# Waits moved onto GpSimd's indirect transfers, and SyncE's last waits nested, in an attention and expert kernel

**Profiler page.** The page is one execution under the profiler, slowest core; times in us unless marked ns, Lnnn a source line. Parts: engine busy times, 40 slices in busy tenths (PEclk is TensorE's granted clock), DMA queues, the critical chain, the costliest instruction groups (busy, mean ns, idle before and its releaser), DMA issues.

```text
span 83.0 us, 2134 instructions
## 1 busy us (share of the span) xinstructions
PE 68.0 (82%) x558; PEld 62.8 (76%) x559; DVE 57.0 (69%) x260; ACT 51.6 (62%) x163; POOL 46.7 (56%) x68
## 2 busy tenths in 40 slices
PE   4994858759996956999999999999999999977000
PEld 4972438658972934999999999999999999966000
DVE  2285796974036652934999998999888885788810
ACT  0643729601026399439989999999999968884100
POOL 6960419601877877877874877734334444234550
PEclk9999999995557998589999999999999999999985
DMA  0996999991794356256746556535255300100110
GB/s 8 298 292 191 304 295 296 342 419 40 225 267 147 67 119 234 67 111 137 190 159 175 175 174 170 185 123 141 77 173 154 130 30 2 42 32 32 38 34 1
DMA packets 8413, 12.65 MB, mean 152 GB/s; under 512 B 1295, under 2 KB 3986, under 8 KB 8400
## 3 DMA queue, kind: packets, MB, share of 16 engines
q1 hardware_dynamic: 5984, 9.59, 36.1%
q0 software_dynamic: 1216, 2.38, 12.4%
q10 hardware_dynamic: 1200, 0.53, 2.3%
HBM read 10.32 MB, written 2.36 MB: 153 GB/s over the span
## 4 chain that ended last, share of the span: by engine, by line
PE 63%; DVE 13%; DMA 7%; ACT 6%; issue 4%; POOL 2%; ACTq 1%; DVEq 0%; POOLq 0%
PE bank L1001 20%; PE bank L1019 19%; DMA xe<-in_L_attn_x_dram 7%; PE bank L993 3%; PE bank L1010 3%; PE bank L899 2%; PE bank L1012 2%; PE bank L1011 2%; PE bank L938 2%; PE bank L950 2%; ACT th L765 1%; PE bank L947 1%; ACT gs L756 1%; DVE in_slot L522 1%; POOL out_dram L387 1%
## 5 line engine op out<-in xcount | busy, mean ns | idle before, releaser
L387 POOL DMA_INDIRECT out_dram<-xg,to_row x19 | 18.8, 991 | 18.0 <-DVE xg L648 15.3
L756 ACT ACTIVATE gs<-bank,b1t 128x128 f32<-128x128 f32 x76 | 23.1, 368 | 6.3 <-PE bank L1019 6.1
L380 POOL DMA_INDIRECT xg<-token_rows,from_row x19 | 18.3, 965 | 10.0 <-issue 5.5
L1001 PE MATMUL bank<-xTs,w1r 128*128 128x128 f32 x152 | 21.0, 284 | 0.3 <-DVE xTs L595 0.3
L1019 PE MATMUL bank<-w2s,gs 128*128 x152 | 20.6, 280 | 0.0
L1001 PEld LDWEIGHTS bank<-xTs,w1r 128*128 128x128 f32 x152 | 19.2, 199 | 0.6 <-DVE xTs L595 0.5
L1019 PEld LDWEIGHTS bank<-w2s,gs 128*128 128x128 f32 x152 | 19.2, 197 | 0.0
L765 ACT ACTIVATE th<-zs,xg 128x128 f32<-128x128 f32 x19 | 7.7, 404 | 2.4 <-DVE zs L626 2.3
L741 ACT ACTIVATE xns<-xg 128x128 f32<-128x128 f32 x16 | 7.9, 501 | 0.3 <-issue 0.3
L620 DVE SCALAR_TENSOR_TENSOR sg<-bank,xg,sg 128x128 f32<-128x128 f32 x19 | 6.5, 345 | 1.5 <-ACT sg L747 1.4
L1010 PE MATMUL bank<-mat_hi,xT_hi 128*128 128x256 f32 x19 | 6.9, 366 | 0.6 <-DVE sg L620 0.6
(11 more groups left out here) (157 smaller groups left out, 105.5 us busy)
## 6 DMA issues: line engine op xcount, KB each, us to landing
w1r<-in_L_ffn_W_dram SPq DMA_DIRECT2D x19, 256.0 KB, 2.9
token_rows<-xe SPq DMA_DIRECT2D x2, 544.0 KB, 4.2
xe<-in_L_attn_x_dram SPq DMA_DIRECT2D x2, 256.0 KB, 3.5
xe<-in_L_attn_x_dram ACTq DMA_DIRECT2D x2, 256.0 KB, 4.9
b2s<-in_L_ffn_b_dram SPq DMA_DIRECT2D x1, 512.0 KB, 5.7
xg<-token_rows,from_row POOLq DMA_INDIRECT x19, 3.3
out_dram<-xg,to_row POOLq DMA_INDIRECT x19, 2.4
wqkv<-in_L_attn_w_qkv_dram SPq DMA_DIRECT2D x1, 192.0 KB
```

Of the source, the lines that this page charges most:

```text
L380: g.indirect_dma_start(xg[:, k, :], None, rows, At(ap=from_row[:, k:k + 1], axis=0)).then_inc(row_in[k % FLIGHT], 16)
L387: g.indirect_dma_start(out_v, At(ap=to_row[:, k:k + 1], axis=0), xg[:, k, 0:P], None, bounds_check=T - 1, oob_is_err=False).then_inc(resul ...
L756: last = a.activation(gs[odd][:, c * P:(c + 1) * P], hT_ps[odd][:, c * P:(c + 1) * P], ACT.Gelu, bias=b1t[:, c, k:k + 1])
L1001: last = t.matmul(hT_ps[odd][:, c * P:(c + 1) * P], w1r[k % RING][:, c * P:(c + 1) * P], xTs[k % XT_RING][:], start=True, stop=True)
```

**Starting point.**

| what | value |
|---|---|
| time before, median of 3 runs | 83.55 us (83.3 to 83.73) |
| the profiled execution's own time | 84.87 us |
| its span, first to last instruction | 83.0 us |
| TensorE busy | 68.0 us, 82% of the span |
| VectorE busy | 57.0 us, 69% |
| ScalarE busy | 51.6 us, 62% |
| GpSimd busy | 46.7 us, 56% |
| TensorE's share of the chain that ended last | 63% |
| scatter, issue to landing (median) | 2.4 us |

**Reference program.**

```python
xn = _layernorm(x, axis=-1)
s = _L0_attn_ref(xn, ...)          # attention over channels: a 128x128 matrix per batch
g = _silu(_L0_ffn_ref(xn, ...))    # each token goes to the best one of 8 experts
x = x + s * g
...
expert_idx = jnp.argmax(router_probs, axis=-1)
h = jax.nn.gelu(x @ w1 + bb1, approximate=False)
return h @ w2 + bb2
...
out = p_max * next_states
```

**Modification.** Three waits change their place. The wait for the row table goes from an instruction of its own ahead of the first gather onto that gather. The wait for a tile's sum goes from an instruction of its own onto the tile's scatter. SyncE's waits for late results, which were one branch after the other from the last tile down, become nested branches: the tests are made from tile 17 up, and the waits follow from the last used tile down.

```diff
-            for k in reversed(range(SURE, NT)):
-                with if_used(sp, row_off[NT], k):
-                    sp.wait_ge(late_result_out[k - SURE], 16)
+            def wait_late(k):
+
+                if k < NT:
+                    with if_used(sp, row_off[NT], k):
+                        wait_late(k + 1)
+                        sp.wait_ge(late_result_out[k - SURE], 16)
+
+            wait_late(SURE)
             sp.wait_ge(result_out, 16 * SURE)
...
-            pool.wait_ge(rows_out, 16 * NB)
             pool.wait_ge(from_ready, 1)
             for k in range(NT):
...
-                    g.indirect_dma_start(xg[:, k, :], None, rows, At(ap=from_row[:, k:k + 1], axis=0)
-                                         ).then_inc(row_in[k % FLIGHT], 16)
+                    gather = g.indirect_dma_start(xg[:, k, :], None, rows, At(ap=from_row[:, k:k + 1], axis=0))
+                    if k == 0:
+                        gather.wait_op(rows_out, 16 * NB, "sem-ge")
+                    gather.then_inc(row_in[k % FLIGHT], 16)
 
             pool.wait_ge(to_ready, 1)
             for k in range(NT):
                 with if_used(pool, used, k):
-                    pool.wait_ge(o_ready, k + 1)
-                    g.indirect_dma_start(out_v, At(ap=to_row[:, k:k + 1], axis=0), xg[:, k, 0:P], None,
-                                         bounds_check=T - 1, oob_is_err=False
-                                         ).then_inc(result_out if k < SURE else late_result_out[k - SURE], 16)
+                    scatter = g.indirect_dma_start(out_v, At(ap=to_row[:, k:k + 1], axis=0), xg[:, k, 0:P], None,
+                                                   bounds_check=T - 1, oob_is_err=False)
+                    scatter.wait_op(o_ready, k + 1, "sem-ge")
+                    scatter.then_inc(result_out if k < SURE else late_result_out[k - SURE], 16)
```

**Effect.** New time over old: 0.9866, so faster.

| what | before | after |
|---|---|---|
| median of 17 runs | 84.33 us (83.3 to 86.53) | 83.28 us (82.45 to 86.17) |
| ratio, after to before | 1 | 0.9866, 95% interval [0.9825, 0.9907] |
| profiled execution's own time | 84.87 us | 82.57 us |
| its span | 83.0 us | 80.7 us |

The kernel became faster. The medians of before differ (83.55 us earlier, 84.33 us here) because more executions were added, some of them disturbed; the ratio leaves out those that took over 1.5% more than the fastest of their own kernel, so that its limit is 83.69 us after and 84.55 us before. If one limit of 84.0 us is put on both, the mean of after, from ten executions, is 0.75 us under that of before, from five.

A forecast was written before the change was run, and what follows sets the result against it. TensorE paces the loop, and the end is a chain of last VectorE sum, last scatter's issue, its landing and SyncE's last wait. 83.55 - 0.2 (scatter) - 0.2 (branch) = 83.15 us, range 82.7 to 83.6 us.

The forecast's parts named there:

- The end is the only place that counts: TensorE paces the loop untouched; first gather and all scatters but the last are off the path, so only the end counts.
- The scatter's term: Last scatter on GpSimd: wait moved onto it; 0.06 us sure, up to 0.48 us possible, 0.2 us taken.
- The branch's term: SyncE's end: nesting puts all branches before the waits, removing tile 17's branch after tile 18's landing; 0.2 us taken.
- The strongest way to not faster: Scatter's 0.73 us is all handling after the wait, SyncE's branch is hidden; only 0.06 us goes, time 83.5 us.
- The sum: Whole kernel: 83.55 us less 0.2 us for the scatter and 0.2 us for the branch, giving 83.15 us.

The follow-up runs named there:

- second comparison: The whole change measured once more beside the kernel before: ratio 0.9894 [0.9841, 0.9947], 0.9 us (0.4 to 1.3).

**Why the direction was right and the two terms were mis-sized.**

The main cause of the gain: the last transfer to the output, a scatter on GpSimd, starts 0.28 us after the VectorE sum that it waits for, where it started 0.79 us after it. This 0.51 us is shown in each kernel that has the wait on the transfer: the whole change twice, the scatters' waits alone (ratio 0.9941), and a kernel in which tile 17 had the new form (0.28 us) and tile 18, the last, the old one (0.79 us). SyncE's shorter end adds 0.1 us. That is 0.6 us, 0.7% of 84.33 us, seen in the traces.

The prediction took 0.2 us for each of the two, 83.15 us in all, with a range of 82.7 to 83.6 us, and held a change of under 0.5% a little likelier (0.5) than a gain above that (0.44). That the measured 83.28 us lies so close to 83.15 us is in part luck: the kernel before took 84.33 us here and not the 83.55 us that the sum began with, and the gain was larger than forecast.

Point by point:

- **The end is the only place that counts.** The prediction held that the gathers and all scatters but the last are off the path. The runs bear that out. Moving the gather's wait alone gave 0.9995. The other scatters that wait for their sum came 0.5 us sooner behind it too, and the loop kept its pace: sums of tiles in mid-loop stand 2.25 us apart before and after, and from the loop's first product to the end of the last sum it is 45.16 and 45.17 us. The kernel with only the last tile's wait put back ahead of its scatter had a ratio of 0.9932, a larger gain than the 0.1 us its trace shows; but the kernel before against itself was off by as much, and with one limit of 84.0 us on both kernels' executions the gain was 0.20 us.
- **The scatter's term: 0.2 us was taken, 0.51 us came.** This step failed in size. The prediction counted 0.06 us as sure, the register move ahead of the scatter, and let the remaining 0.73 us up to the scatter's start go "in part"; with the 0.31 us between back-to-back gathers as what must stay, it put the most at 0.48 us. The profile had a better split already. In the chain of before, the move is followed by 0.51 us of issue, then by the sequencer's next instruction, and 0.23 us after that the scatter starts. Between the two instructions stands the scatter alone, so the 0.51 us can be read as the sequencer's handling of it, and only the 0.23 us as what has to follow the sum. With the wait on the transfer the traces show just this: next instruction 0.05 us after the sum, start 0.23 us later. That the 0.51 us is spent ahead of the wait now is argued from the rows; no row shows the handling itself.
- **The branch's term: 0.2 us was taken, 0.10 us came.** The prediction priced the test that nesting takes out of SyncE's end by one on VectorE, with its wait 0.33 us between two operations; that was too dear. From the last scatter's start to the end of the span it took 2.95 us before and 2.85 us after; with the nesting alone, 2.85 us.
- **The strongest way to not faster** was that the 0.73 us all stands behind the wait wherever that is put, and that SyncE's branch is hidden. The 0.28 us rules out the first, the 0.1 us the second.
- **The sum**: 0.4 us was forecast, 0.6 us is shown. The measured ratio of 0.9866 says 1.1 us (0.8 to 1.5), a second comparison 0.9 us (0.4 to 1.3). The traces show no further gain, save 0.2 us in the time of the last sum, which is there before the loop begins and which two kernels with nothing changed ahead of the loop also showed between them (77.81 and 77.99 us). The ratios themselves are uncertain by that much: the kernel before measured against itself gave 1.0077, which is 0.65 us. They also count the executions of the two kernels up to different limits, in the first comparison 83.69 us after and 84.55 us before. With one limit of 84.0 us the gain is 0.75 and 0.56 us, and 0.04 us the other way for the kernel before against itself. So the times agree with 0.6 us to within 0.2 us. That the rest of the 1.1 us comes from the limits alone is not shown.

The Trainium skill's "Perfetto Trace Analysis", section "DMA Instruction — SWDGE (GPSIMD)", has the sequencer decode such a transfer and push it into a wait queue, where it waits for its semaphores and then moves on to the cores that write its descriptors. The order of the steps agrees with the trace, where 0.51 us left the stretch behind the sum and 0.28 us stayed. The page also has the sequencer free for the next instruction while the transfer waits; here the next test comes only 0.05 us after the sum, as if the sequencer had stood at the transfer.

**What to carry to other kernels.**

Where a GpSimd transfer is the last link of a chain, try its wait on the transfer and not ahead of it, which gave 0.51 us here; in the rows, look for "issue" between the sequencer's last instruction before the transfer and its next one after it, for that is what was paid early here. On a transfer that nobody waited for, here the first gather, the same edit was worth nothing. A gain below one per cent should be read from the duration that it changes, in several traces, before it is read from the ratio: measure the unchanged kernel against itself once to learn what a ratio is worth, and count the executions of both kernels up to the same limit.

**What was not expected of the hardware.**

- In these traces a GpSimd indirect transfer that is issued after a separate wait starts 0.79 us after the releasing event. For 0.51 us of it the sequencer shows no instruction, half as long as the 0.98 us that the transfer then keeps GpSimd busy.
- The same kernel at the same work had its first products in the loop at two clocks: in 30 to 35 us of the span the granted clock was 0.76 in one execution and 1.00 in another. With the dip the last sum came at 79.30 and not at 77.81 us. Of these 1.49 us, 0.26 us was there when the loop's first product began (32.91 against 32.65 us); the other 1.2 us arose in the loop, twice the change's effect. The three traces with a dip at the loop's start took 46.4 to 46.5 us from the loop's first product to the end of the last sum, the five without it 45.2 to 45.4 us, whatever the kernel.

The windows, 30 to 35 us, of the two executions of the kernel before (us, then busy us of PE, PEld, DVE, ACT and POOL, granted clock, DMA share, GB/s), first with the dip, then without:

```profile
30.00:35.00 5.00, 3.73 (x20) 3.30 (x20) 3.31 (x14) 3.87 (x11) 3.78 (x5) 0.76 0.50 163
```

```profile
30.00:35.00 5.00, 4.00 (x28) 3.40 (x29) 3.27 (x15) 3.81 (x12) 3.78 (x5) 1.00 0.56 166
```
